# A decoder layer with mixture of experts: no unread products in TensorE's queue, and a new order of the steps

**Profiler page.** How to read it: one execution, slowest core, us unless ns; L and a number is a source line. 1 busy time by engine, 2 the same in 40 slices (tenths; PEclk the granted TensorE clock), 3 DMA queues, 4 the chain that set the end, 5 groups by cost and what they waited for, 6 DMA issues and landing times.

```text
span 820.4 us, 19920 instructions
## 1 busy us (share of the span) xinstructions
PE 675.2 (82%) x8014; PEld 446.7 (54%) x8014; DVE 476.7 (58%) x1262; ACT 429.0 (52%) x908; POOL 233.4 (28%) x204
## 2 busy tenths in 40 slices
PE   0259799998999989998989987889899999999300
PEld 0136466656666565655564544668566666666200
DVE  2965777777867777766536235665333333333276
ACT  1467858878595877866345754134244444444200
POOL 4312231304031130001010883067122222222474
PEclk9979789998999999999989999899999999999855
DMA  7082000000000000000008910022111111111253
GB/s 260 0 282 98 1 2 3 2 2 1 3 2 3 2 2 2 2 2 2 2 2 293 373 32 1 1 78 104 58 46 60 59 59 59 59 59 52 65 149 120
DMA packets 39877, 49.30 MB, mean 60 GB/s; under 512 B 5649, under 2 KB 31983, under 8 KB 39788
## 3 DMA queue, kind: packets, MB, share of 16 engines
q1 hardware_dynamic: 34796, 37.51, 13.7%
q0 software_dynamic: 3072, 8.39, 3.2%
q10 hardware_dynamic: 1920, 2.13, 0.8%
HBM read 31.51 MB, written 16.52 MB: 59 GB/s over the span
## 4 chain that ended last, share of the span: by engine, by line
PE 59%; DVE 19%; ACT 11%; DMA 4%; issue 3%; POOL 2%; SPq 1%; ACTq 0%; DVEq 0%; POOLq 0%
PE psum L1115 12%; PE psum L1137 6%; PE psum L771 4%; PE psum L992 4%; PE psum L1075 3%; PE psum L1061 2%; PE psum L971 2%; PE psum L895 2%; PE psum L1125 2%; POOL early L752 2%; PE psum L1014 2%; DVE late L1701 2%; PE psum L958 2%; PE psum L995 2%; PE psum L924 1%
## 5 line engine op out<-in xcount | busy, mean ns | idle before, releaser
L1115 PE MATMUL psum<-early,late 128*128 x468 | 107.4, 379 | 0.7 <-issue 0.6
L771 PE MATMUL psum<-late,ident_bf 125*128 125x512 bf16 x324 | 82.8, 385 | 1.5 <-DVE x L1683 1.5
L742 POOL TENSOR_TENSOR late<-late 128x512 bf16<-128x512 f32 x39 | 42.6, 1091 | 144.0 <-ACT late L1437 144.0
L695 POOL TENSOR_TENSOR early<-x,early 128x512 f32<-128x512 f32 x40 | 52.4, 1329 | 106.6 <-PE psum L824 99.4
L1115 PEld LDWEIGHTS psum<-early,late 128*128 128x128 bf16 x468 | 45.8, 98 | 47.4 <-issue 1.1
L1885 DVE TENSOR_TENSOR late<-late,psum 128x512 f32<-128x512 f32 x39 | 26.9, 690 | 69.4 <-PE psum L1115 66.3
L704 POOL TENSOR_TENSOR early<-early 128x512 f32<-128x512 f32 x16 | 18.6, 1162 | 162.1 <-DVE early L1658 162.1
L1137 PE MATMUL psum<-early,late 128*128 x468 | 57.3, 273 | 0.0
L1437 ACT ACTIVATE late<-late 128x512 bf16<-128x512 f32 x39 | 24.6, 631 | 57.9 <-DVE late L1885 57.9
L1621 DVE TENSOR_TENSOR early<-early 128x512 f32<-128x512 f32 x56 | 41.8, 746 | 16.4 <-PE psum L895 13.6
L1061 PE MATMUL psum<-late,early 128*128 128x256 bf16 x384 | 45.1, 272 | 3.1 <-DVE late L1860 3.1
(11 more groups left out here) (276 smaller groups left out, 1493.7 us busy)
## 6 DMA issues: line engine op xcount, KB each, us to landing
x_slots<-zeros SPq DMA_DIRECT2D x1, 4992.0 KB, 22.1
late<-x_slots SPq DMA_DIRECT2D x39, 128.0 KB, 2.2
y_slots<-late SPq DMA_DIRECT2D x39, 128.0 KB, 1.7
early<-in_w1T SPq DMA_DIRECT2D x8, 512.0 KB, 10.4
early<-in_w3T SPq DMA_DIRECT2D x8, 512.0 KB, 10.4
early<-in_w2T SPq DMA_DIRECT2D x8, 512.0 KB, 10.5
x<-in_x SPq DMA_DIRECT2D x8, 256.0 KB, 9.4
out<-late SPq DMA_DIRECT2D x16, 128.0 KB, 2.0
```

Source lines behind the costliest of these rows:

```text
L695: e.tensor_tensor(xn[:, j].rearrange("p (i d) -> p i d", i=NT), x[:, b * NT:(b + 1) * NT, :], bcast(norm_w[:, j], NT), ALU.mult).then_inc( ...
L742: e.tensor_tensor(tl_r[k % 2], h_r[k % 2], th_r[k % 2], ALU.subtract).then_inc(*th_g.of(k, "lo"))
L771: e.matmul(banks[2], ident_bf[0:KH, :], pick[0:KH].rearrange("p n k -> p (n k)")[:, 0:512], start=True, stop=True)
L1115: mm = e.matmul(bank[:], xx[:, d, :], w_part(expert + 1, half, part, d * F, F), start=pi == 0 and d == 0, stop=pi == 2 and d == DC - 1)
```

**Starting point.**

| | before |
|---|---|
| time, median of 3 | 820.33 us (818.26 to 824.62) |
| profiled execution: its time, its span | 822.25 us, 820.4 us |
| mean granted TensorE clock | 0.942 |
| TensorE busy with products | 675.2 us, 82% |
| VectorE busy | 476.7 us, 58% |
| ScalarE busy | 429.0 us, 52% |
| GpSimd busy | 233.4 us, 28% |
| line 771, unread products | 324, 82.8 us |
| waits of TensorE for another engine, 80 to 540 us, the longest one | 5.7 us |

**Computes.**

```python
x = _layernorm(x + _L0_attn_ref(x, ...))           # gated linear attention, 4 heads, quantised projections
x = _layernorm(x + _L0_xattn_ref(x, ctx_1024, ...)) # 16 heads over 77 context rows
x = _layernorm(x + _L0_ffn_ref(x, ...))            # softmax router, top 2 of 8 experts, and a shared expert
# x: (8, 256, 256); experts: silu(x @ w1.T) * (x @ w3.T) @ w2.T with 512 inner columns
def gla_scan(q, k, v, gk):
    def step(S, inp):
        S = exp(gt)[..., None] * S + kt[..., None] * vt[..., None, :]
        o = einsum('bhk,bhkv->bhv', qt, S)
...
def _L0_ffn_ref(...):
    scores = softmax(xt @ gate_w.T)
    _, indices = top_k(scores + gate_bias, 2)
    for e in range(8):
        y = y + _mlp(xt, w1[e], w2[e], w3[e]) * combine[:, e:e + 1]
    return y + _mlp(xt, sw1, sw2, sw3)
```

**Change tried.**

`warm`, its planned times and the list `out_av` that it uses are taken out, and the planned times of all steps on all four engines are others, `PLAN_END` among them. The instructions of the other steps and what they wait for stay.

```diff
@@ tensor(e)
-            out_av = []
-
-            def warm():
-
-                for _ in plan["warm"]:
-                    yield
-                    w.wait_ge(*con_a.at(0, "pick"))
-                    if out_av:
-                        w.wait_ge(*out_v.at(out_av[-1], "r1"))
-                    e.matmul(banks[2], ident_bf[0:KH, :], pick[0:KH].rearrange("p n k -> p (n k)")[:, 0:512], start=True, stop=True)
...
@@ outputs(b)
                     bank = banks[2 + i]
-                    out_av.append(b)
...
@@ the order of TensorE's queue
                   *[planned(s(b), plan[s.__name__][b]) for b in range(B) for s in (turn, project, levels, outputs, cross, router)],
-                  planned(warm(), plan["warm"]), route(), shared(), tiles())
+                  route(), shared(), tiles())
@@ PLAN["tensor"], the cross attention of batches 0 and 7
-        "cross": [[98.58, 100.35, 103.28, 105, 106.97, 108.94, 114.98, 117.37, 119.69, 123.86, 129.51, 139.28, 145.24],
+        "cross": [[104.3, 105.62, 109.02, 111.03, 113.01, 115.43, 119.39, 120.27, 124.32, 129.46, 136.78, 144.18, 155.09],
...
-                  [447.28, 448.59, 451.52, 453.24, 455.22, 457.18, 461.83, 462.59, 464.92, 467.82, 470.56, 473.95, 479.67]],
+                  [489.61, 491.38, 496.11, 498.81, 501.65, 504.47, 508.56, 509.44, 513.24, 517.29, 521.89, 526.45, 535.67]],
@@ PLAN["tensor"], the router of batches 6 and 7
-                   [444.44, 445.76],
-                   [491.81, 493.55]],
+                   [483.31, 485.97],
+                   [544, 545.77]],
...
-        "warm": [72.49,
-                 73.54, 75.66, 75.87, 76.08, 76.3, 76.51, 77.7, 96.01, 96.43, 96.86, 97.29, 97.71, 98.14, 102.74,
...
-PLAN_END = 510.7
+PLAN_END = 549.1
```

More of the change, by code:

```diff
@@ L79 @@
         "prep": [21.11],
[L80 to L88, removed]
@@ L89 @@
-        "project": [[37.04, 37.22, 38.1, 38.97, 39.83, 40.78, 41.64, 44.76, 46.6],
[7 rows of a table removed]
-        "levels": [[42.23, 59.21, 62.6, 64.91, 69, 70.98, 73.75, 75.15, 76.92],
[7 rows of a table removed]
[L105 to L112, removed]
@@ L113 @@
-        "cross": [[98.58, 100.35, 103.28, 105, 106.97, 108.94, 114.98, 117.37, 119.69, 123.86, 129.51, 139.28, 145.24],
[7 rows of a table removed]
[L121 to L126, removed]
-                   [444.44, 445.76],
-                   [491.81, 493.55]],
-        "warm": [72.49,
[24 rows of a table removed]
+        "context": [52.8, 55.05, 63.8, 65.52, 67.54, 69.32, 71.63, 73.64, 78.39, 84.14],
@@ new lines @@
+        "turn": [[31.77, 32.76, 35.32, 37.3, 38.29],
+                 [57.12, 58.04, 59.99, 60.58, 61.39],
+                 [85.1, 97.06, 97.98, 98.92, 99.84],
+                 [141.17, 142.09, 151.16, 153.25, 158.47],
+                 [188.72, 192.24, 194.63, 203.25, 206.71],
+                 [237.15, 258.06, 258.51, 260.19, 262.48],
+                 [291.94, 294.58, 295.04, 297.38, 297.84],
+                 [341.2, 352.23, 355.71, 356.76, 357.21]],
+        "project": [[39.2, 40.15, 41.03, 41.9, 42.76, 44.79, 45.51, 48.56, 50.65],
[7 rows of a table added]
@@ new lines @@
+        "levels": [[43.62, 58.95, 61.85, 64.94, 66.96, 71.05, 73.35, 75.42, 79.03],
[7 rows of a table added]
+        "outputs": [[81.16, 82.13, 90.86, 91.77, 93.67, 94.55],
+                    [127.52, 133.22, 154.17, 158.92, 159.38, 161.36],
+                    [183.06, 184.03, 197.23, 197.69, 202.81, 203.7],
+                    [228.79, 230.76, 250.73, 251.65, 252.59, 253.51],
+                    [285.85, 286.82, 299.98, 300.66, 305.19, 305.63],
+                    [332.87, 334.75, 343.9, 344.45, 347.29, 347.72],
+                    [380.36, 384.29, 402.57, 403.49, 408.15, 409.02],
+                    [438.71, 440.68, 458.38, 459.3, 460.25, 464.34]],
@@ L154 @@
+        "cross": [[104.3, 105.62, 109.02, 111.03, 113.01, 115.43, 119.39, 120.27, 124.32, 129.46, 136.78, 144.18, 155.09],
[7 rows of a table added]
+        "router": [[163.15, 164.46],
+                   [211.39, 212.7],
+                   [267.71, 271.09],
+                   [314.08, 315.59],
+                   [361.82, 364.78],
+                   [423.68, 426.28],
+                   [483.31, 485.97],
+                   [544, 545.77]],
     },
@@ L156 @@
         "prep": [12],
-        "context": [52.8, 55.76, 57.33, 59.41, 61.41, 63.4, 65.12, 67.46, 69.21],
-        "quantise": [[14, 14.4, 21.17, 26.26, 27.25, 30.2, 31.19, 32.17],
[7 rows of a table removed]
-        "turn": [[28.52, 29.51, 33.16, 33.85, 35.12],
-                 [72.23, 72.93, 73.74, 76.77, 77.46],
-                 [102.17, 102.87, 104.93, 108.87, 112.6],
-                 [159.28, 159.97, 162.08, 163.85, 164.54],
-                 [195.54, 196.23, 197.51, 199.98, 203.16],
-                 [245.8, 250.55, 251.24, 253.83, 254.52],
-                 [288.74, 296.44, 297.53, 300.02, 300.71],
-                 [335.03, 341.08, 341.77, 345.39, 346.08]],
@@ L174 @@
-        "project": [[38.31, 39.18, 39.68, 40.04, 40.9, 41.84, 43.76, 45.68],
[7 rows of a table removed]
-        "gates": [[53.93, 56.77],
-                  [95.61, 98.43],
-                  [152.1, 154.77],
-                  [192.34, 195],
-                  [226.12, 235.16],
-                  [279.46, 285],
-                  [325.75, 332.28],
-                  [377.75, 384.01]],
-        "levels": [[74.43, 75, 76.28, 78.15],
-                   [123.6, 124.16, 128.85, 134.02],
-                   [177.54, 178.1, 180.35, 182.96],
-                   [222.8, 223.37, 225.62, 229.57],
-                   [274, 274.56, 276.43, 278.93],
-                   [316.82, 317.39, 319.4, 325.23],
-                   [363.14, 363.7, 364.98, 368.83],
-                   [408.58, 409.14, 411.39, 413.99]],
@@ L198 @@
-        "outputs": [[80.76, 82.7, 83.67, 87.3, 87.99, 90.6, 91.3, 95.27, 97.44],
[7 rows of a table removed]
-        "cross": [[99.7, 115.69, 119.05, 119.54, 122.63, 123.11, 127.83, 128.32, 134.53, 135.01, 143.21, 149.37, 151.11],
[7 rows of a table removed]
-        "router": [[153.92, 157.27],
-                   [204.07, 206.22],
-                   [259.13, 261.27],
-                   [303.72, 305.87],
-                   [348.61, 350.85],
-                   [392.44, 394.59],
-                   [445.11, 447.25],
-                   [492.89, 495.11]],
@@ L222 @@
-        "weights": [449.04, 450, 454.73, 456.71, 458.67, 462.44, 465.26, 466.22, 468.15, 470.9, 471.86, 474.19, 476.41, 478.81, 480.84, 483.06, 485.28, 487.5, 489.71, 491.93, 494.15, 496.37, 498.59, 500.8, 503.02, 505.24, 507.46],
+        "context": [52.8, 62.65, 63.65, 65.47, 66.76, 69.53, 71.25, 73.56, 80.42],
+        "quantise": [[14, 14.4, 15.13, 30.64, 31.62, 32.61, 33.6, 35.17],
[7 rows of a table added]
+        "turn": [[34.58, 36.56, 37.55, 38.42, 39.41],
+                 [59.26, 59.84, 60.66, 61.24, 62.06],
+                 [95.1, 98.18, 99.1, 100.04, 100.63],
+                 [143.32, 143.9, 152.53, 154.37, 160.18],
+                 [190.17, 198.41, 203.72, 204.71, 207.38],
+                 [246.07, 259.46, 260.04, 260.86, 263.14],
+                 [293.75, 295.76, 296.35, 303.07, 309.82],
+                 [353.01, 353.6, 356.38, 358.35, 358.94]],
@@ new lines @@
+        "project": [[41.23, 42.1, 42.61, 42.97, 43.83, 45.72, 47.63, 49.55],
[7 rows of a table added]
+        "gates": [[53.93, 56.75],
+                  [88.17, 91.41],
+                  [120.12, 122.79],
+                  [183.27, 186.42],
+                  [237.36, 245.54],
+                  [290.31, 298.56],
+                  [339.54, 343.06],
+                  [399.15, 405.86]],
+        "levels": [[74.12, 74.68, 76.14, 79.92],
+                   [114.88, 115.44, 117.51, 124.52],
+                   [178.56, 179.12, 180.54, 182.31],
+                   [223.72, 224.28, 225.56, 227.97],
+                   [280.72, 281.28, 283.09, 284.63],
+                   [327.65, 328.22, 329.5, 332.08],
+                   [372.43, 372.99, 375.18, 378.13],
+                   [431.35, 431.92, 435.34, 437.49]],
@@ new lines @@
+        "outputs": [[84.6, 85.23, 86.84, 90, 90.71, 92.93, 93.52, 97.62, 101.22],
[7 rows of a table added]
+        "cross": [[104.97, 119.84, 123.43, 123.92, 127.73, 128.21, 133.43, 134.54, 140.21, 141.04, 151.37, 160.77, 162.01],
[7 rows of a table added]
+        "router": [[163.81, 211.24],
+                   [212.05, 267.56],
+                   [270.29, 287.31],
+                   [314.93, 329.99],
+                   [362.94, 372.31],
+                   [424.8, 433.2],
+                   [485.32, 495.76],
+                   [545.12, 548.13]],
@@ L223 @@
+        "weights": [474.03, 474.99, 483.22, 484.35, 485.82, 486.78, 488.16, 489.29, 491.23, 492.58, 494.8, 497.02, 499.24, 501.46, 509.29, 510.25, 513.58, 517.63, 518.59, 522.23, 523.19, 526.3, 527.74, 529.96, 532.18, 535.59, 543.85],
     },
     "vector": {
```

(114 more changed lines are left out.)

**Predicted.** The prediction took TensorE's fixed in-order queue to bound the kernel up to the last router, then an untouched shared-expert stage. From 820.4 us, +52.2 - 14.7 = +37.5 gave 858; less 10, likeliest 848 us, range 824 to 866.

**After the run.** New time over old: 1.0397, so slower.

| | before | after |
|---|---|---|
| time, median | 822.48 us (4 runs) | 856.78 us (853.69 to 866.78, 4 runs) |
| ratio to before | | 1.0397, 95% interval 1.0335 to 1.0459 |
| span of the profiled execution | 820.4 us | 851.9 us |
| mean granted TensorE clock | 0.942 | 0.849 |
| TensorE busy with products | 675.2 us | 658.4 us |

The change makes the kernel 34.3 us slower by the medians (856.78 - 822.48). TensorE lost 82.8 us of unread products, but its busy time fell by only 16.8 us: the products that are left take longer.

A forecast was written before the change was run, and what follows sets the result against it.

The forecast's parts named there:

- What it adds is the new order: Up to the last router: the new order delays it by 52.2 us, mostly by batches following each other more slowly.
- The last batch's own 10 us: Last batch, cross attention to router: 54.4 us in the new plan, 44.5 before, as if at a lower clock.
- The new order's planned times as a forecast: Last router planned at 544.00, 52.2 us later; 10 taken off as old late batches ran ahead and slow clocks may not come.
- The run of 70 products behind the last router: Between last router and shared stage: 15.12 us of unread products on the chain; their removal gains 14.7 us.
- From there to the end untouched: From the shared-expert stage's start to the kernel's end: nothing changes, 321.6 us.
- The other side: Between batches the clock stays 1.00, new order as tight, only 15 us behind last router go: 805 us; faster by over 1%: 0.12.

**Why the prediction was right in size, and what each step of it was worth.**

**The main cause is TensorE's clock: with the unread products gone, TensorE has less work and is granted a lower clock.** With the old order kept and the products alone taken out, the kernel took 877.44 us against 823.9 (ratio 1.0697), at a mean clock of 0.831 against 0.94. With all 324 products in their places but 32 columns wide, it took 878.79 us, the same as with none. So in that order neither the places in the queue nor the waits matter, only TensorE's work. Removing the products costs 53.5 us in the old order, and the new order without products is about 20 us faster than the old one without them (856.78 against 877.44 us); together the change costs 34.3 us. In the changed kernel four groups of cross attention products, same shapes and counts, were busy 28.6 us longer.

The Trainium skill, "TensorE: Matmul & The Clock Gate", section "Part 1: The HAM clock gate (the "warmup" mystery)", says that "the default state is throttled, and activity releases the throttle". The traces here agree: 0.50 while TensorE stands idle at the end of the kernel, 1.00 from 240 to 400 us with the products, 0.72 from 240 to 320 us with narrow ones.

**The new order has a price of its own when products are there.** With 431 or 176 full products put into the new order the kernel took 858.53 and 862.93 us, 34.6 and 40.8 us above the kernel before, though the mean clock was 0.925 and 0.894. So either half of the change, made alone as far as the products could be placed, slows the kernel by as much as both together or more, and the 34.3 us can't be split between the two by adding. What is shown is that the removal alone is enough, and that it acts through the clock.

**The prediction: 848 us, 824 to 866, slower.** Direction and size held, 856.78 us. The terms of its sum were nearly right; what failed is the reason given for them.

- *"What it adds is the new order": the removal of the products was put down as a gain of 14.7 us, and the whole lag to the new order, about 10 us of it with a slow clock in the last batch and the rest as batches following each other more slowly.* This is the step that failed. The removal alone, in the old order, cost 53.5 us. The clock fell in all batches (from 80 to 160 us it was 0.77, where it was 0.91), and without products the new order is the better one. Against the old order the new one is slower only where products are there, and then most of its lag comes with a clock that is nearly back: batch 0's cross attention ended 15.4 us later than before in the changed kernel, and still 11.5 us later with 431 products put back, at 0.87 from 80 to 160 us.
- *The last batch's own 10 us.* The number held: its router came 58.3 us after that of batch 6 (523.79 - 465.50), against 48.1 before (481.14 - 433.02). That is luck, as two things cancel. Up to the last step of its cross attention the batch took 16.3 us longer (49.9 against 33.7), at a granted clock of 0.50 against 1.00. From there to the router it took 6.1 us less (8.4 against 14.5), since VectorE's small operations were no longer held up beside GpSimd. Even the 16.3 us are not shown to be the clock's alone: with 176 products, at 0.87, the same stretch took 46.3 us.
- *The new order's planned times as a forecast: the last router 52.2 us later, less 10 us since the old plan's late batches ran ahead of it.* Seen were 42.7 us, so these terms together were right to half a microsecond. They told nothing of the reason. The 10 us were also taken off in case slow clocks didn't come; they came.
- *The run of 70 products behind the last router costs 14.7 us, since it is on the chain.* In the changed kernel 12.5 us were won back there, because the new order had most of ScalarE's weight pieces done by then. As a price of the run itself it was mis-sized: with the run alone taken out the kernel took 823.35 us against 823.9. In the kernel before, ScalarE had its weight pieces, which go at GpSimd's pace, and a table load behind it only 2.2 us before the products let the next stage start. The chain of waits named the products alone, as the later of the two.
- *From there to the end untouched, 321.6 us.* From the second set of the stage's transposes on it took 321.1 us against 319.8 (851.9 - 530.83, 820.4 - 500.65). The 4.0 us by which the span passed the sum (851.9 against 847.9) are these 1.3, 2.2 of the 14.7, and 0.5 of the lag.
- *The other side: the clock stays at 1.00, and 805 us.* Its condition failed: the clock was 0.60 to 0.90 in all stretches from 80 to 560 us.

**What stays open.** Why the new order is slower than the old one when products are there. With 431 products 75 us of them lay on the chain from 80 to 520 us. With 176 it was only 6.0% of that stretch, against 7.6% in the kernel before, and the wait for GpSimd in front of ScalarE's copy of the last batch's cross attention led by only 3.7 us. The clock was not fully back in either. Whether the new order would be as good as the old one with better placed products and ScalarE's pieces moved back wasn't tried.

**What to carry to other kernels.**

Work that nothing reads can be worth its time where an engine's clock follows its activity: before taking it out, look at the granted clock of each stretch and at the mean length of one product at either level, not at the busy share. Test it by shrinking the work and leaving the entries of the queue: if the time goes to that of no entries at all, the work was what counted. A long entry on the chain of waits is worth only its lead over the next wait behind it: taking out 15 us of products gave 2.2 us, and a lower clock took 2 us of that back. And where a change has two halves, make each of them alone from both ends: here each half alone cost at least as much as the whole.

**What the runs showed of the hardware that wasn't expected.**

VectorE's smallest operations became long beside GpSimd. In the kernel before, this is line 1648 (two columns, from and to `stx`), minimum, median and maximum in ns, then first and last start:

```profile
L1648 DVE SCALAR_TENSOR_TENSOR stx<-stx x8: 160/161/2045, 148.2 to 477.9; 128x2 f32<-128x2 f32 x8
```

And this is the same operation in the kernel after, line 1611:

```profile
L1611 DVE SCALAR_TENSOR_TENSOR stx<-stx x8: 160/161/161, 163.8 to 522.5; 128x2 f32<-128x2 f32 x8
```

The 2,045 ns one ran while GpSimd worked at its weight pieces back to back, about 2.1 us each (7 pieces in 14.64 us from 465.30 on). In the kernel after GpSimd stood idle then (5.12 us before its piece at 524.76). Three of these operations took 2.06 us each on the chain of before, 473.75 to 479.98, against 0.17 us each in the kernel after, so the kernel before paid about 5.7 us there that the changed one doesn't. The Trainium skill, "SBUF — State Buffer", section "SBUF: two separate sides", says that a VectorE operation with two SBUF inputs and a GpSimd operation that reads SBUF exclude each other from a shared pair of ports for a whole instruction. The lengths agree with that: the short operation lasts as long as one GpSimd piece.
